# A second, shifted copy of a halo in the unused half of its operand: three matmuls for six

## The edit

The silu halo operand's rows 64 to 127, which held zeros, receive the same halo shifted by one column, and the first weight tile's rows 64 to 127 receive the weights of the other column offset. One product (three matmuls) then replaces two (six). The shifted halo is brought by four more transfers an image, issued from Pool's queue ahead of that iteration's `norm_event`; before the first of them Pool waits until TensorE has used the halos of the image before, and until silu's low part is there.

```diff
@@ kan_spread: the weights
+                        for side in range(2):
+                            row, y = 4 * C + side * HALO + s * C, 3 * side
+                            at = halo_weights(part, PAIRS - 1, 1)
+                            tile = W2[:, at:at + P].bitcast(F32).rearrange("p (u f) -> p u f", f=4 * C)
+                            yield (tile[row:row + C, :, y * C:(y + 1) * C],
+                                   src[2 * side * C:(2 * side + 1) * C, 4 * (PAIRS - 1):4 * (PAIRS - 1) + 2])
@@ the transfers
+        def shifted_silu_halos():
+            own, halo = feature(BASES), halo_tile(PAIRS - 1)
+            for side, y in enumerate((3, 0)):
+                for s in range(2):
+                    src = own[s * 4 * C + y * C:s * 4 * C + (y + 1) * C].bitcast(F32)
+                    row = 4 * C + side * HALO + s * C
+                    to = halo[row:row + C].bitcast(F32)
+                    if side == 0:
+                        yield to[:, :, RW - 1:TS - 1], src[:, :, 0:TS - RW]
+                    else:
+                        yield to[:, :, 0:TS - RW - 1], src[:, :, RW + 1:TS]
@@ Pool
+            def silu_halos(b):
+                if b:
+                    pool.wait_ge(tile_used, used(b - 1, "halo1"))
+                pool.wait_ge(silu_lo, b + 1)
+                for dst, src in shifted_silu_halos():
+                    pool.dma_start(dst, src).then_inc(shifted_rows, 16)
+
+            silu_halos(0)
             norm_event(1, 5)
             norm_event(1, 6)
+            silu_halos(1)
             norm_event(1, 7)
...
             for b in range(B - 2):
+                silu_halos(b + 2)
                 norm_event(2, b)
                 if 1 <= b < B - 3:
                     out_part(b - 1, out_dmas(b - 1))
@@ ScalarE, ahead of writing silu's high part
                         act.wait_ge(halo_rows[KAN_SETS], b * 64)
+                        act.wait_ge(shifted_rows, b * 64)
@@ TensorE, halo_steps
                 if g == 1:
                     pe.wait_ge(halo_rows[KAN_SETS], (b + 1) * 64)
-                    halo_step(bank, PAIRS - 1, False)
+                    pe.wait_ge(shifted_rows, (b + 1) * 64)
+                    products(bank, [([W2[:, halo_weights(part, PAIRS - 1, 1):][:, 0:P] for part in range(2)],
+                                     at_shift(halo_tile(PAIRS - 1), P, 0))], False, False)
```

More of the change, by code:

```diff
@@ L407, in build @@
         halo_rows = [sem(f"halo_rows{r}") for r in range(KAN_SETS + 1)]
+        shifted_rows = sem("shifted_rows")
         out_staged = sem("out_staged")
```

## The program it belongs to

```python
x = x + grid_of_convs(gn(x))        # L0: 4 x 4 cells of 3x3 convolutions with relu
x = x + circular_conv(gn(x))        # L1: 3x3, periodic
x = x + kan_conv(gn(x))             # L2: below
x = x + conv3x3(gn(x)) + bias       # L3

def kan_conv(x):                                    # the third block
    patches = extract_patches(x, 3, 1, 1)           # the 3x3 neighbourhood of each pixel, zero outside
    bspl = b_splines(patches, grid)                 # 8 cubic B-spline bases of every value
    base_w = base_weight.sum(axis=2)
    spl_w = (spline_weight * spline_scaler[..., None]).sum(axis=2)
    out = einsum('bjhwn,ijn->bihw', silu(patches), base_w)
    out = out + einsum('bjhwns,ijns->bihw', bspl, spl_w)
    return out + bias_weight[None, :, None, None]
```

## The kernel as it stood

| | us |
|---|---|
| median of 3 runs | 1280.51 (1276.78 to 1286.53) |
| the profiled execution | 1276.08, span 1274.3 |
| TensorE busy in the span | 1188.7 (93%) |
| TensorE, VectorE, ScalarE busy of 25 us, 1150 to 1175 us | 24.65, 24.61, 23.49 |
| granted TensorE clock, 1075 to 1100, 1100 to 1125, 1150 to 1250 us | 1.00, 0.89, 1.00 |
| one high part of a group on ScalarE (L1254), one of two low parts on VectorE (L1553) | 1.97, 1.25 |
| one `l3_rows` on ScalarE: two of L1125, one of L1266 | 0.81 each, 0.65 |
| means of RS (L872) and NBI (L874) on Pool, 1125 to 1250 us | 1.79, 1.30 |

### Profiler output for the unedited kernel

How to read it: one execution, slowest core, us unless ns; L and a number is a source line. 1 busy time by engine, 2 the same in 40 slices (tenths; PEclk the granted TensorE clock), 3 DMA queues, 4 the chain that set the end, 5 groups by cost and what they waited for, 6 DMA issues and landing times.

```text
span 1274.3 us, 15021 instructions
## 1 busy us (share of the span) xinstructions
PE 1188.7 (93%) x5174; PEld 883.6 (69%) x5174; DVE 763.8 (60%) x967; ACT 677.3 (53%) x737; POOL 376.4 (30%) x544
## 2 busy tenths in 40 slices
PE   3788999999999999989999999999999878989995
PEld 2665677766666677766666677777777766777773
DVE  6798962475556522256655552236665689989952
ACT  1577854354544434345454443444435598789821
POOL 6212333344511012412122303534133432103212
PEclk9899999999999999999999999999999889989997
DMA  5899999999999867899889978978799214767773
GB/s 147 229 241 247 291 263 262 210 178 213 200 195 213 211 184 200 208 188 206 215 190 189 215 201 217 247 199 229 197 194 188 52 27 72 111 106 112 124 124 57
DMA packets 104687, 234.22 MB, mean 184 GB/s; under 512 B 36884, under 2 KB 49764, under 8 KB 96164
## 3 DMA queue, kind: packets, MB, share of 16 engines
q1 hardware_dynamic: 82624, 181.90, 63.9%
q0 software_dynamic: 15808, 24.31, 10.2%
q10 hardware_dynamic: 6180, 27.06, 6.8%
HBM read 124.15 MB, written 85.75 MB: 165 GB/s over the span
## 4 chain that ended last, share of the span: by engine, by line
PE 64%; SPq 12%; DVE 10%; DMA 5%; issue 4%; ACT 3%; POOL 1%; ACTq 0%; DVEq 0%; POOLq 0%
PE PB L1724 56%; SPq L807 9%; PE PB L1693 7%; DMA S<-lattice 2%; DVE S L1560 2%; DVE S L1566 2%; DMA F<-F 1%; DVE S L1573 1%; DMA lattice<-S 1%; DVE F L1553 1%; PE PB L1684 1%; SPq L838 1%; SPq L786 1%; ACT F L1142 1%; DVE F L1453 1%
## 5 line engine op out<-in xcount | busy, mean ns | idle before, releaser
L1724 PE MATMUL PB<-F,WA 128*96 128x512 f32 (+1 forms) x3792 | 916.7, 403 | 26.4 <-DVE F L1465 14.0
L1724 PEld LDWEIGHTS PB<-F,WA 128*96 128x96 f32 (+1 forms) x3792 | 662.3, 175 | 271.6 <-issue 22.0
L1153 ACT ACTIVATE S<-PB,BIAS 96x512 f32<-96x512 f32 (+1 forms) x320 | 213.2, 684 | 326.9 <-PE PB L1724 322.1
L1142 ACT ACTIVATE F<-S 128x2116 fp32r<-128x2116 f32 (+4 forms) x160 | 261.4, 1634 | 168.2 <-DMA S<-lattice 79.6
L1453 DVE TENSOR_TENSOR F<-S,F 128x1089 fp32r<-128x1089 f32 (+2 forms) x80 | 121.4, 1518 | 180.4 <-ACT F L1142 179.5
L1455 DVE TENSOR_TENSOR F<-S,F 128x1058 fp32r<-128x1058 f32 x64 | 80.7, 1261 | 182.9 <-ACT F L1142 182.6
L1465 DVE CAST F<-F 64x528 fp32r<-64x528 f32 (+4 forms) x304 | 184.3, 656 | 3.5
L905 POOL DMA_DIRECT2D WA<-taps x76 | 56.0, 738 | 361.1 <-ACT S L1153 343.1
L1693 PE MATMUL PB<-F,WA 128*128 128x512 f32 x576 | 145.7, 410 | 13.4 <-DVE F L1553 13.4
L1693 PEld LDWEIGHTS PB<-F,WA 128*128 128x128 f32 x576 | 111.0, 194 | 42.5 <-issue 14.5
L1456 DVE TENSOR_TENSOR F<-S,F 64x1058 fp32r<-64x1058 f32 x64 | 79.9, 1248 | 0.0
(11 more groups left out here) (130 smaller groups left out, 740.7 us busy)
## 6 DMA issues: line engine op xcount, KB each, us to landing
S<-lattice SPq DMA_DIRECT2D x448, 66.1 KB, 4.6
lattice<-S SPq DMA_DIRECT2D x32, 817.5 KB, 5.7
S<-lattice SPq DMA_DIRECT2D x160, 136.1 KB, 3.5
S<-lattice SPq DMA_DIRECT2D x72, 272.5 KB, 4.9
lattice<-S SPq DMA_DIRECT2D x52, 272.5 KB, 4.0
lattice<-S ACTq DMA_DIRECT2D x48, 272.5 KB, 4.8
lattice<-S ACTq DMA_DIRECT2D x16, 817.5 KB, 6.3
S<-lattice SPq DMA_DIRECT2D x160, 70.1 KB, 3.3
```

Of the source, the lines that this page charges most:

```text
L1142: act.activation(piece_view(s, h, 0), raw_view(s, h), ACT.Copy).then_inc(hi_ready, 1)
L1153: act.activation(wide(to[:, at:at + TS])[:, :, 0:RX], pixels(RING_BANK[n % SLOTS_O][0:cell.rows, :]), ACT.Relu, bias=BIAS[0:cell.rows, k:k ...
L1724: last = nc.tensor.matmul(bank, WA[0:rows, first:first + cell.rows], wide(FZ[0:rows, i % SLOTS_F, base:base + TS])[:, :, 0:RX], start=j == ...
```

## Expected

VectorE and the halo loop bound images at 23.7 us; Pool's queue closes a loop of 25.3 to 26.6. Five images add 8 to 14 us less the tail, slow matmuls perhaps 2.6 in some: plus 8 to 20, 1293 us, range 1282 to 1305.

## On the chip

Run time went up by 1.5%.

| | before | after |
|---|---|---|
| median, us | 1281.77 (1276.78 to 1286.53, 4 runs) | 1300.04 (1299.02 to 1301.55, 4 runs) |
| ratio | 1 | 1.0154, 95% interval 1.0117 to 1.019 |
| span of the profiled execution, us | 1274.3 | 1297.2 |
| TensorE matmuls | 5174 | 5150 |
| moved by Pool's DMA queue from 1040 us on, MB | 1.71 | 3.66 |

A forecast was written before the change was run, and what follows sets the result against it.

The forecast's parts named there:

- RS and NBI: Pool's scale and bias, a term of the image loop coming after TensorE's release: 3.1 to 4.4 us.
- The queue's order: Pool's wait for TensorE's release delays a normalisation; ScalarE waits some 5 us, an image takes 25.3 to 26.6 against 23.7.
- the issues: Pool's four added issues, a term of the image loop: 2.28 us, as for the stores.
- the 51 matmuls: TensorE's work from the image's start to the release, a term of the image loop: 12.3 us.
- One reading: In the shown image, TensorE's release came at 1160.18 us, when SyncE sent its own silu halos.
- The transfers themselves: Added transfers in Pool's queue: four issues counted at 2.28 us, no term for their bytes.
- The end: Behind 1216.93 us the chain is 138 matmuls; six fewer gain 1.4 us.
- The clock: TensorE idles 3 us or more before each image; slower matmuls after it may add 2.6 us to some images.
- The sum: The whole change was expected to add 8 to 20 us.
- the forecast mechanism: Loop over TensorE's release, Pool's issues and norm, ScalarE's rows and high part: 25.3 to 26.6 us an image.
- The forecast's way to no loss: With VectorE waiting, RS and NBI run in 1.5 us, the loop stays within 23.7, only the tail counts: 1279 us.

## Afterwards

### Why it became slower, and where the prediction was right and wrong

**The main cause.** The kernel became 18.3 us slower because each image's 0.25 MB of added transfers, and the wait ahead of them in Pool's queue, lengthen two loops that both lead from TensorE's work on one image to ScalarE's high part of the next. One goes over Pool's queue: TensorE's release of the old halos, four issues, scale and bias (RS and NBI), ScalarE's fourth-block rows. The other goes over the halos of the first four bases: SyncE's eight issues and their landing. What the three matmuls free is idle time there: put in alone, they took 1280.83 us, ratio 1.0009. Against 143.3 us before, the intervals of six images take 157.9. With scale and bias made ahead of the transfers they still take 153.6, with the transfers cut to a thirtieth of their bytes (most of the shifted halo left out) 153.4, and with both edits 146.1. Behind the last image's start the bytes count and the order doesn't: 63.8 us in the changed kernel, 63.7 with the order mended, 58.9 with short transfers, 57.4 before.

**The queue's order: right, but one loop of two.** The prediction said that the wait for TensorE's release would hold back a normalisation that already had its input, that ScalarE's fourth-block rows would wait about 5 us for it, and that an image would take 25.3 to 26.6 us. The rows waited 5.89, 5.75, 4.08, 4.08 and 0.66 us in images 2 to 6, and the five intervals from image 2 on average 26.5 us (before: 24.0). In images 2 and 3 these rows set the start of the high part; in images 4 and 5 the halos landed 0.4 us later still, and in image 6 RS and NBI took 0.75 us and the halos alone decided. With the short transfers this loop by itself held images 2 to 4 at 28.3, 27.8 and 25.8 us. Of the terms, the issues took 2.0 us (2.3 forecast), RS and NBI 4.3 us twice, 2.7 twice and 0.75 once (3.1 to 4.4 forecast), and the 51 matmuls 13.9 us in image 3 (12.3). One reading was some 0.7 us late: 1160.18 us, taken for TensorE's release, is when SyncE had done its eight issues before, and the matmuls behind which the release comes ended at about 1159.2. The sum counted the matmuls and isn't touched by it.

**The transfers themselves: the step that failed.** The prediction counted the issues of the four transfers and gave their bytes no price. The DMA engines were already 89% busy in the stretch where the bytes come. The DMA view of the kernel before over 10.1 us from SyncE's first issue of an image's halos (1154.9 to 1165 us):

```profile
DMA packets 880, 1.36 MB, mean 135 GB/s; under 512 B 192, under 2 KB 880, under 8 KB 880
...
q1 hardware_dynamic: 880, 1.36, 89.2%
```

and that of the changed kernel over 12 us from the same issue (1166 to 1178 us; the columns are packets, MB and share of 16 engines, q0 is Pool's queue, q1 SyncE's):

```profile
DMA packets 1008, 1.62 MB, mean 135 GB/s; under 512 B 256, under 2 KB 944, under 8 KB 1008
...
q1 hardware_dynamic: 880, 1.36, 75.8%
q0 software_dynamic: 128, 0.25, 14.8%
```

The rate is the same 135 GB/s, so 0.25 MB more take some 1.9 us more (0.25 MB divided by 135 GB/s, an estimate). The leg from the last issue to the high part grew by nearly as much, 1.6 us on average: from 4.8 to 5.5 us to 6.2 to 6.9. In the two runs with short transfers it was 5.0 to 5.7 us where the chain held it. The first interval shows it by itself, since no fourth-block row stands ahead of image 2's high part: 25.2 us against 23.2, and 23.8 with the short transfers. With scale and bias made first, all six intervals had this leg in the chain; the three that began with matmuls at full speed took 24.5, 25.3 and 25.0 us, the others 25.4 to 27.0. The Trainium skill says on its page "DMA: Bandwidth & Descriptors" (section "Issuing engines are not separate DMA queues") that transfers run on the same 16 engines and interleave whichever engine starts them; these rows agree, with 0.25 MB of Pool's queue beside 1.36 MB of SyncE's at an unchanged total rate.

**The end: wrong in its sign.** The prediction took 138 matmuls in a row as the end's limit and six fewer as 1.4 us. With the three matmuls alone the end gained 0.5 us, as TensorE then waited 1.19 us for the last halos. In the changed kernel the end was 6.5 us longer: 2.8 us because the last halos landed later, with TensorE idle for 2.57 us (about half of it as the 36 matmuls ahead of their issue took 10.33 us, where they took 8.84 at full clock), 1.1 us from there to the last issue, where the first 24 matmuls behind that pause took 7.48 us and those of the run with the matmuls alone 5.94, and 2.5 us in an ending behind the last issue that is 8.2 us long in place of 5.6. The order made no difference there; the short transfers gave back 5.0 us, and with them both groups of matmuls ran at full clock again (8.82 and 5.96 us); the longer ending stayed.

**The clock: right in kind, smaller and more often.** The prediction saw TensorE idle for 3 us or more before each image and allowed 2.6 us for some images after that; the pauses ahead of images 2 to 7 were 2.3 to 6.3 us. In the changed kernel 36 matmuls at an image's start took 10.30 to 10.45 us in images 2, 4, 5 and 7 and 8.84 in image 6, where the granted clock was 1.00 (in image 3, 39 took 11.06 us, in image 6 9.53); a pause of 2.33 us stood ahead of the fast one and 2.34 us ahead of one of the slow ones. That is about 1.5 us each, and these matmuls lie in both loops. By these rows some 6 us of the six intervals and 3 us of the end went with the lower clock, against 2.6 us in one image before: as an estimate, 6 to 7 of the 21.0 us by which the two profiled executions differ from image 1's start on. It goes with the pauses that the two loops make (before, images 5 to 7 began behind pauses of 0.35 to 0.47 us and none was slow); with the matmuls alone two images were slow too, and the time stayed.

**The sum.** Plus 8 to 20 us was forecast and 18.3 came, near the upper end. The size was met with one of the two loops missing, and in so far by luck. With the short transfers, which leave the forecast mechanism nearly by itself, the stage from image 0's first matmul on grew by 11.6 us (234.0 to 245.6); with the full ones it grew by 21.0 (to 255.0). So some 9 us came only with the bytes, which had no term, and the wide range took them in. The forecast's way to no loss, with RS and NBI so short that Pool's loop doesn't bind, did come about with the short transfers, but only in the last two intervals (24.0 and 23.7 us), where the two took 0.76 us.

**What stays open.** With both edits 5 us more than with the matmuls alone are left in the stage, a good half of it in the ending behind the last issue. What makes that ending longer, and how the other half is shared by the issues, their waits and the clock, wasn't separated.

### What to carry to other kernels

Before half-empty operands are filled to save matmuls, ask what fills them: here three matmuls (0.7 us of TensorE) were paid with 0.25 MB that took 1.9 us of DMA engines which were at 89% in that very stretch. A wait put ahead of work in an engine's queue delays all that follows it there (ScalarE's rows waited 4 to 6 us in four images), so place it behind whatever already has its input. Here that alone gave nothing, since the other loop stayed. And where several loops have nearly the same length (VectorE 23.65, halos about 23.6, TensorE some 23 us an image), mending one cause shows little: test the edits together before a cause is ruled out.

### What the hardware showed beside this

The ending. Behind the last issue of the program, two stores from Pool's queue, the span of the changed kernel (1297.2 us) goes on for 8.2 us (these stores were issued from 1287.94 to 1289.04 us), and that of the kernel before (1274.3 us) for 5.6 us (1267.57 to 1268.67 us).

In three experiments with the 32 added issues on Pool's queue (full transfers with the normalisation first, short ones, short ones with the normalisation first) it was 8.1 to 8.3 us; with the three matmuls alone it was 5.5. So it goes with the issues, not with the bytes; why isn't shown.

The added bytes also slowed SyncE's issues. Its four silu issues of an image took 2.5 to 3.7 us before, 3.7 to 4.9 beside Pool's full transfers, and 2.7 to 3.1 when those moved 2 KB each instead of 62.

Two tiny operations on Pool changed their length, NBI by up to twelve times. In image 5 of the changed kernel NBI, of 128 x 1 elements, ran from 1198.86 to 1200.97 us, beside a VectorE operation on two SBUF operands that ended at 1200.92; an image later it took 0.18 us. The timeline of the changed kernel (start, us, engine, line, operation):

```profile
1198.57 2.35 DVE L1593 SCALAR_TENSOR_TENSOR S<-S 128x2112 f32<-128x2112 f32 x1
1198.86 2.11 POOL L894 TENSOR_TENSOR NBI<-GM,RS 128x1 f32<-128x1 f32 x1
...
1223.66 0.18 POOL L894 TENSOR_TENSOR NBI<-GM,RS 128x1 f32<-128x1 f32 x1
```

The Trainium skill's page "SBUF — State Buffer" (section "SBUF: two separate sides") has VectorE and GpSimd share a port pair as an exclusive lock for a whole instruction, also where a VectorE operation has two SBUF inputs and GpSimd reads SBUF; the common end of the two operations agrees with it. RS and NBI together were 2.7 to 4.3 us of Pool's loop in images 2 to 5, and 0.75 us in image 6, where the loop didn't bind.
